# Window sums of a linear attention: whole, first-key and last-key products, edges subtracted on VectorE

### What does this kernel compute?

```python
def _L1_attn_ref(x, Wq, bq, Wk, bk, Wv, bv):
    bs, w = 256, 256
    nb = S // bs
    halo = w - 1                       # 255
    W = bs + 2 * halo
    q = x @ Wq.T + bq
    k = x @ Wk.T + bk
    v = x @ Wv.T + bv
    k_pad = jnp.pad(k, ((0, 0), (halo, halo), (0, 0)))
    v_pad = jnp.pad(v, ((0, 0), (halo, halo), (0, 0)))
    idx = (jnp.arange(nb) * bs)[:, None] + jnp.arange(W)[None, :]
    attn = jnp.einsum('bnqh,bnkh->bnqk', q_blk, k_pad[:, idx, :]) * scale
    out = jnp.einsum('bnqk,bnkh->bnqh', attn, v_pad[:, idx, :])
```

### Which lines change?

The values are kept in two versions: whole, and with everything zeroed but the first key of a block's first half and the last key of its second half (GpSimd makes it in one pass, with a mask made once at the start). TensorE forms four products of 128 columns: the first-key product, the whole product of both halves, and the last-key product. VectorE adds the whole product to the three windows, waits for its own copy, and subtracts the last-key product behind and the first-key product ahead.

```diff
--- before.py
+++ after.py
@@ -119,7 +119,7 @@
         rsm = [sb(f"rsm{k}", [P, 4, 4]) for k in range(2)]
         q1 = sb("q1", [P, 2, T])
         k3 = sb("k3", [P, 4, P])
-        v3 = sb("v3", [P, 4, 3, P])
+        v3 = sb("v3", [P, 4, 2, P])
         mst = sb("mst", [P, WR, P])
         mcur = sb("mcur", [P, 2, P])
         t1 = sb("t1", [P, 2, T])
@@ -161,6 +161,7 @@
             [sem(f"{n}{k}") for k in range(2)] for n in
             ("tokens_turned", "summed", "mean_made", "squared", "rsqrt_step"))
         offset_made, scaled, norm_turned, normed = (sem(n) for n in ("offset_made", "scaled", "norm_turned", "normed"))
+        edge_step, window_step = sem("edge_step"), sem("window_step")
         centred, centred_stored = sem("centred"), sem("centred_stored")
         l1_q_made, l1_q_stored, l1_kv_made, l1_kv_stored, edges_masked, block_summed, window_added = (
             sem(n) for n in ("l1_q_made", "l1_q_stored", "l1_kv_made", "l1_kv_stored", "edges_masked",
@@ -350,10 +351,8 @@
 
             def mask_edges(m):
                 pool.wait_ge(l1_kv_stored, 2 * m + 2)
-                for s in (0, 1):
-                    last = nc.gpsimd.tensor_tensor(v3[:, :, 2 * s, :], v3[:, :, 1, :],
-                                                   edges[:, s, :].unsqueeze(2).to_broadcast([P, 4, P]), ALU.mult)
-                last.then_inc(edges_masked, 1)
+                nc.gpsimd.tensor_tensor(v3[:, :, 1, :], v3[:, :, 0, :],
+                                        edges[:, 0, :].unsqueeze(2).to_broadcast([P, 4, P]), ALU.mult).then_inc(edges_masked, 1)
 
             def break_ties(m):
                 pool.wait_ge(compared, m + 1)
@@ -400,6 +399,10 @@
                         gate_parts(n - 3)
 
             pool.wait_ge(consts_loaded, CONSTS)
+            nc.gpsimd.tensor_tensor(edges[:, 0, :], edges[:, 0, :], edges[:, 1, :], ALU.mult).then_inc(edge_step, 1)
+            pool.wait_ge(edge_step, 1)
+            nc.gpsimd.tensor_scalar(edges[:, 0, :], edges[:, 0, :], -1.0, 1.0, ALU.mult, ALU.add).then_inc(edge_step, 1)
+            pool.wait_ge(edge_step, 2)
             pool.wait_ge(consts_made, 6)
             for slot in range(END):
                 if slot - 1 in TOTAL_AT:
@@ -735,7 +738,7 @@
                 kv = ps0[:, :].rearrange("p (a n) -> p a n", a=2)
                 v.tensor_tensor(k3[:, 2 * i:2 * i + 2, :], kv[:, :, 0:P],
                                 bkv1_s[:, 0:P].unsqueeze(1).to_broadcast([P, 2, P]), ALU.add)
-                v.tensor_tensor(v3[:, 2 * i:2 * i + 2, 1, :], kv[:, :, P:2 * P],
+                v.tensor_tensor(v3[:, 2 * i:2 * i + 2, 0, :], kv[:, :, P:2 * P],
                                 bkv1_s[:, P:2 * P].unsqueeze(1).to_broadcast([P, 2, P]), ALU.add).then_inc(l1_kv_stored, 1)
 
             def add_windows(m, i):
@@ -744,20 +747,22 @@
                     dve.wait_ge(window_scaled, m - 3)
                 if m or i:
                     dve.wait_ge(window_added, 2 * m + i)
+
+                every, first_key, last_key = (ps0[:, part * P:(part + 1) * P] for part in range(3))
+                behind, own, ahead = (mst[:, ring_slot(m, i + part), :] for part in range(3))
                 if m % NCH == 0 and i == 0:
-                    for part in (1, 2):
-                        last = v.tensor_copy(mst[:, ring_slot(m, i + part), :], ps0[:, part * P:(part + 1) * P])
-                    last.then_inc(window_added, 1)
-                    return
-                first = ring_slot(m, i)
-                if first + 1 < WR:
-                    have = mst[:, first:first + 2, :].rearrange("p a n -> p (a n)")
-                    v.tensor_tensor(have, ps0[:, 0:2 * P], have, ALU.add)
+                    v.tensor_copy(own, every)
+                elif ring_slot(m, i) + 1 < WR:
+                    have = mst[:, ring_slot(m, i):ring_slot(m, i) + 2, :]
+                    v.tensor_tensor(have, every.unsqueeze(1).to_broadcast([P, 2, P]), have, ALU.add)
                 else:
-                    for part in (0, 1):
-                        have = mst[:, ring_slot(m, i + part), :]
-                        v.tensor_tensor(have, ps0[:, part * P:(part + 1) * P], have, ALU.add)
-                v.tensor_copy(mst[:, ring_slot(m, i + 2), :], ps0[:, 2 * P:3 * P]).then_inc(window_added, 1)
+                    v.tensor_tensor(behind, every, behind, ALU.add)
+                    v.tensor_tensor(own, every, own, ALU.add)
+                v.tensor_copy(ahead, every).then_inc(window_step, 1)
+                dve.wait_ge(window_step, 2 * m + i + 1)
+                if m % NCH or i:
+                    v.tensor_tensor(behind, behind, last_key, ALU.subtract)
+                v.tensor_tensor(ahead, ahead, first_key, ALU.subtract).then_inc(window_added, 1)
 
             def l1_residual(m):
                 dve.wait_ge(attended, m + 1)
@@ -1010,9 +1015,11 @@
                 pe.wait_ge(l1_q_stored, m + 1)
                 if i:
                     pe.wait_ge(window_added, 2 * m + 1)
-                for u in range(2):
-                    last = mm(ps0[:, 0:3 * P], k3[:, 2 * i + u, :],
-                              v3[:, 2 * i + u, :, :].rearrange("p a n -> p (a n)"), start=(u == 0), stop=(u == 1))
+                first, second = 2 * i, 2 * i + 1
+                mm(ps0[:, P:2 * P], k3[:, first, :], v3[:, first, 1, :], start=True, stop=True)
+                mm(ps0[:, 0:P], k3[:, first, :], v3[:, first, 0, :], start=True, stop=False)
+                mm(ps0[:, 0:P], k3[:, second, :], v3[:, second, 0, :], start=False, stop=True)
+                last = mm(ps0[:, 2 * P:3 * P], k3[:, second, :], v3[:, second, 1, :], start=True, stop=True)
                 last.then_inc(block_summed, 1)
 
             def l1_attend(m):
```

### Where does the old version spend its time?

One profiled execution on the slowest core, in us unless ns is written; L12 is line 12 of the kernel. 1 busy time (PEld: TensorE's weight loads), 2 busy tenths in 40 slices (PEclk: granted clock), 3 DMA queues, 4 the chain that ended last, 5 costly groups with the idle time before them and its releaser, 6 DMA issues.

```text
span 2160.3 us, 34936 instructions
## 1 busy us (share of the span) xinstructions
PE 2012.6 (93%) x11812; PEld 1281.8 (59%) x11903; DVE 1795.9 (83%) x3204; ACT 1600.7 (74%) x3122; POOL 682.2 (32%) x1704
## 2 busy tenths in 40 slices
PE   3889999999999999999999999999999999999876
PEld 1555566655666666665666666665566666666542
DVE  4888888897888888888888898888788888888834
ACT  3788877778777777788677888777787777788720
POOL 0122233332233333332233333333333333333332
PEclk9999999999999999999999999999999999999997
DMA  2698888776788878786678777787667877777810
GB/s 68 130 173 164 159 153 153 148 134 121 141 153 151 148 146 152 147 154 135 121 140 153 151 154 151 152 151 132 119 131 147 149 149 140 144 147 146 155 32 15
DMA packets 1083173, 297.47 MB, mean 138 GB/s; under 512 B 1068156, under 2 KB 1070684, under 8 KB 1082996
## 3 DMA queue, kind: packets, MB, share of 16 engines
q1 hardware_dynamic: 1080224, 293.94, 72.5%
q10 hardware_dynamic: 2772, 1.31, 0.2%
HBM read 18.35 MB, written 8.39 MB: 12 GB/s over the span
## 4 chain that ended last, share of the span: by engine, by line
PE 61%; DVE 18%; ACT 7%; DMA 6%; issue 6%; POOL 1%; SPq 0%; DVEq 0%; POOLq 0%; ACTq 0%
PE psS L958 18%; PE ps L1060 10%; DVE probs L706 7%; PE psO L976 7%; PE psO L978 7%; PE psO L977 7%; DMA turned_p<-split 6%; DVE split L716 5%; PE ps L1014 3%; ACT probs L461 2%; PE ps L1004 2%; PE ps L1056 2%; ACT split L472 2%; PE ps L997 1%; PE ps L1032 1%
## 5 line engine op out<-in xcount | busy, mean ns | idle before, releaser
L461 ACT ACTIVATE probs<-psS,nb,sc 128x1024 f32<-128x1024 f32 x512 | 614.8, 1201 | 235.8 <-DVE probs L706 234.2
L706 DVE TENSOR_SCALAR_CACHE_REDUCE probs<-psS,nsc 128x1024 bf16<-128x1024 f32 x512 | 655.0, 1279 | 146.2 <-PE psS L958 142.8
L716 DVE SCALAR_TENSOR_TENSOR split<-probs,weight,split 128x1024 f16<-128x1024 f32 x512 | 660.0, 1289 | 27.8 <-ACT split L472 21.7
L976 PE MATMUL psO<-turned_p,vh 128*128 128x256 f16 x2048 | 558.7, 273 | 34.3 <-DMA turned_p<-split 32.3
L472 ACT ACTIVATE split<-probs,weight 128x1024 f16<-128x1024 f32 x512 | 585.4, 1143 | 5.4 <-DMA turned_p<-split 2.0
L978 PE MATMUL psO<-turned_p,vl 128*128 128x256 f16 x2048 | 558.8, 273 | 0.0
L977 PE MATMUL psO<-turned_p,vh 128*128 128x256 f16 x2048 | 558.7, 273 | 0.0
L958 PE MATMUL psS<-kh,qh 128*128 128x512 f16 x1024 | 304.9, 379 | 10.4 <-ACT probs L461 7.9
L958 PE MATMUL psS<-kh,ql 128*128 128x512 f16 x1024 | 304.6, 379 | 0.0
L958 PE MATMUL psS<-kl,qh 128*128 128x512 f16 x1024 | 304.6, 379 | 0.0
L976 PEld LDWEIGHTS psO<-turned_p,vh 128*128 128x128 f16 x2048 | 200.8, 98 | 127.0 <-ACT zg L479 36.0
(11 more groups left out here) (175 smaller groups left out, 2433.2 us busy)
## 6 DMA issues: line engine op xcount, KB each, us to landing
h<-x_in SPq DMA_DIRECT2D x32, 256.0 KB, 3.9
turned_p<-split SPq DMA_TRANSPOSE x512, 4.3
tt<-x_in SPq DMA_DIRECT2D x32, 256.0 KB, 3.8
out<-ob SPq DMA_DIRECT2D x32, 256.0 KB, 3.3
ew_s<-expert_w ACTq DMA_DIRECT2D x1, 512.0 KB
wkv_s<-l_wkvT ACTq DMA_DIRECT2D x1, 128.0 KB
bkv_s<-l_bkv_rows ACTq DMA_DIRECT2D x1, 128.0 KB
turned_p<-c_sel ACTq DMA_DIRECT2D x1, 96.0 KB
```

The source lines that it names most:

```text
L461: nc.scalar.activation(probs[:, k % RP, :], bank("scores", k), ACT.Exp, scale=sc[:, :], bias=nb[:, t % 2, g:g + 1], accum_out=rowsum[:, t ...
L706: v.tensor_scalar(probs[:, k % RP, 0:KG // 2].bitcast(bf16), bank("scores", k), nsc[:, :], None, ALU.mult, ALU.min, accum_out=nb[:, t % 2, ...
L716: v.scalar_tensor_tensor(split[:, k % RH, 1, :], probs[:, k % RP, :], weight[:, t % 2, g:g + 1], split[:, k % RH, 0, :], ALU.mult, ALU.sub ...
L976: mm(dst, vh[:, kt, :], high, start=(kt == 0), stop=False)
```

### What were the times without the change?

| what | before |
|---|---|
| median of 3 runs | 2163.72 us (2162.27 to 2164.16) |
| profiled execution, its own time | 2162.18 us |
| its span | 2160.3 us |
| mean granted TensorE clock | 0.991 of full |
| TensorE busy | 2012.6 us, 93% |
| VectorE busy | 1795.9 us, 83% |
| ScalarE / GpSimd busy | 1600.7 us, 74% / 682.2 us, 32% |
| chain that ended last | TensorE 61%, VectorE 18%, ScalarE 7%, DMA 6%, issue 6% |
| TensorE's value products waiting for the transposing DMA | 32.3 us in 31 waits, longest 2.7 |

### Faster or slower?

Slower: a run takes 1.0% more time than it did.

| what | before | after |
|---|---|---|
| median of 4 runs | 2163.17 us (2162.27 to 2164.16) | 2185.86 us (2185.25 to 2186.03) |
| ratio, 95% interval | | 1.0104 [1.0087, 1.0122] |
| span of the profiled execution | 2160.3 us | 2184.0 us |
| TensorE busy | 2012.6 us | 2005.4 us |
| VectorE busy | 1795.9 us | 1821.9 us |

TensorE has less to do, VectorE more, and the kernel takes 22.7 us longer. TensorE's busy time falls by more than the table shows: 91 of its 11903 matmul records are missing from the trace before, and a later run with the same products and all records has 2027.7 us. The mean granted clock is 0.987 of full after and 0.991 before. In the trace after, TensorE ran at half (1.2 of 2.4 GHz) for 3.4 us near 137 and near 485 us, where the trace before is at full clock.

The account below looks back on a forecast made before the run. VectorE's unbroken run from the window addition to the last split's DMA was taken to bound each tile. Its added 1.04 us less some 0.1 returned, taken as 0.9 x 32 = 29 us more, gave 2193 us, likely 2174 to 2202.

Parts of the forecast that it names:

- TensorE saves 0.40 us per block, 25.6 in all: Block products on TensorE: eight records of 128 columns take 0.89 us instead of 1.29, 25.6 us less over 64 blocks.
- VectorE needs 0.52 us more per block, 1.04 per tile, all of it felt, 33 us: Window sums on VectorE: copy finished before the first subtraction, then two subtractions of 0.20 us; about 1.04 us more per tile.
- TensorE's gain returns only the 0.1 us per tile that VectorE waited for the product, so 3 us: Before the first window addition: the shorter product returns only VectorE's wait of some 0.1 us per tile.
- GpSimd's dropped masking pass: Masking of the values on GpSimd: one of two passes goes, but TensorE hardly waits for it.
- The lost time shows as TensorE waiting for the tile's last transposing DMA: End of each tile: 0.9 us goes into the start of the last split's DMA and TensorE's wait, 29 us over 32.
- The strongest way to the other side, slack on VectorE in that stretch, 2138 us: From window additions to last split: added steps vanish in waits, TensorE's 25.6 us gain stays, 2138 us; chance of faster 0.09.

### Why was the prediction right?

The main cause of the 22.7 us is that VectorE's added steps lie in the one stretch of each tile that VectorE sets, while most of TensorE's saving does not. With the new VectorE steps alone, TensorE working as before, the kernel took 2192.97 us, 30.0 more than before; with the new products and the dropped masking pass alone, VectorE not subtracting, it took 2153.25, 9.7 less.

- *TensorE saves 0.40 us per block, 25.6 in all.* Right: a block's product went from 1.29 to 0.89 us.
- *VectorE needs 0.52 us more per block, 1.04 per tile, all of it felt, 33 us.* Right: the trace shows 1.05 us per block instead of 0.54. With the new VectorE steps alone an ordinary tile took 1.03 us longer; the kernel took 30.0 us longer by the medians and 33.0 in the two profiled executions.
- *TensorE's gain returns only the 0.1 us per tile that VectorE waited for the product, so 3 us.* The side was right and the size too small. The wait in an ordinary tile was 0.19 us. The prediction also put GpSimd's dropped masking pass at nothing, because TensorE hardly waits for it. It gave VectorE 0.8 us in the eighth tile of each of the first three images: one group-norm operation took 0.16 us instead of 0.97. Together the shorter products and the dropped pass were worth 7.1 us under the new VectorE steps, and 9.7 without them. The 4 us above the 3, and 30.0 in place of 33, are why the forecast of 2193 us was 7 too high; rounding 0.94 us per tile to 0.9 took about 1 off again.
- *The lost time shows as TensorE waiting for the tile's last transposing DMA.* Wrong in place: that wait stayed at 32 us (32.3 before, 32.0 after), although the DMA of an ordinary tile starts 0.83 us later, as forecast in kind. TensorE's wait for the window sums that ScalarE scales grew from 7.8 to 34.6 us. TensorE is held up earlier in the same stretch, by ScalarE, which is itself held up by VectorE's maxima.
- *The strongest way to the other side, slack on VectorE in that stretch, 2138 us.* It did not come: with as much unused VectorE work added to the kernel before, one step earlier, where VectorE waited 1.21 us for scores, the kernel took 2167.88 us, 4.6 more than before, so slack exists there but not where the change put its work.

Not all of the added time is arithmetic. With the copy moved ahead of the addition, so that no subtraction waits for the instruction before it, the same work took 2176.0 us, 9.9 less than the change. Of these, 7.7 are 0.24 us per tile in the trace; 2.0 stand before the first window sum, where the order can have no part.

### What carries over to other kernels?

A busy engine with 93% of the span is not the bottleneck everywhere: ask for each stretch of the loop which engine runs without a pause, and price a trade between two engines there. The chain of waits with one engine's timeline beside it gave the side, and nearly the size, of a change that shortens TensorE by 25.6 us and lengthens VectorE by about 33, its waits counted. Count a third engine's lost work too, where it may have held up the engine that sets the pace. Where dependent short steps are unavoidable, put an independent instruction between them, and look for a neighbouring step in which the engine waits anyway.

### What did the runs show of the hardware?

VectorE's fp32 operations between SBUF buffers were held up by GpSimd. The same copy of 256 columns took 0.28 us in the tiles where GpSimd was idle and 0.77 in most where GpSimd's masking passes (1.03 to 1.08 us each) ran; the three subtractions after it took 0.69 to 0.70 us without such an overlap and 1.41 with it. In the kernel before, a group-norm operation of one column took 0.97 us beside the second pass, and 0.16 after the change, without that pass. With one operand in PSUM, in the same side step, the copy took 0.42 and the three subtractions 0.68. The Trainium skill, page "SBUF — State Buffer", section "SBUF: two separate sides", says that VectorE and GpSimd share a pair of SBUF ports which one instruction holds to its end while the other is blocked, if the VectorE operation reads two SBUF tensors or runs in a two-port mode. These numbers agree with it.

A wait on the instruction just before cost 0.12 us on VectorE: a subtraction came 0.32 us after the start of a copy that it needed, while independent operations of this size followed at 0.20. The Trainium skill, page "VectorE: DVE Perf Modes", section "The DRAIN you can't avoid", reports of eight copies in a row that a semaphore after each cost nothing extra. For the pair here, a subtraction that waits for a copy, the measurement differs, and it decides.
